# A vision tower of four images per core: order of GpSimd's work in image 0, and the slot of the class logits

### Which function is being tuned?

```python
h = L0_tok_ref(..., x, 256)                      # S4-like kernel: 256 tokens x 256 channels per image
h = concatenate([cls_tok, h], axis=1)            # class row in front: 257 rows
def attn(x):                                     # x = _layernorm(h)
    xn = ln_w * (x - mean) / sqrt(var + 1e-05) + ln_b
    q, k, v = xn @ Wq, *split(xn @ Wkv, 2)       # 16 heads of 64
    q, k = rmsnorm(q, q_gamma, 8.0), rmsnorm(k, k_gamma, 8.0)
    return softmax(q @ k.T) @ v @ Wo
h = h + attn(_layernorm(h))
h = h + ffn(_layernorm(h))                       # 64 groups of 16 relu units, gated sum, projection
```

### Which lines change?

In image 0 the keys of heads 8 to 15 are scaled in front slot 6, straight behind the root that they need, instead of slot 7; the affine of image 0 goes from slot 7, ahead of the scaling, to slot 10, behind the second query root. It gets a semaphore of its own, and the wait for the turning of image 1's rows counts image 1's affine alone. The class logits of images 0 to 2 are turned (`lc`) in slot 0 of the next front instead of slot -4, that is in attention slot 8 (9 in image 0) and not 4 (7 in image 0); their maximum, exponential and sum go from slots -4, -3, -2 to 0, 2, 3. Those of image 3 stay. The order in which front jobs take the two banks changes with it. No work is added or removed.

```diff
--- before.py
+++ after.py
@@ -914,7 +914,7 @@
                ("kt1", 4, "dve"), ("k10", 5, "act"), ("k11", 5, "act"), ("qt2", 6, "dve"), ("qt3", 6, "dve"),
                ("v10", 7, "dve"), ("rs1", 8, "dve"), ("v11", 8, "dve"), ("kt2", 9, "dve"), ("kt3", 10, "dve")]
 
-NEXT_FRONT = [("lc", -4, "act"), ("xt", -4, "dve"), ("k00", -3, "act"), ("k01", -2, "act"), ("qt0", 2, "dve"),
+NEXT_FRONT = [("xt", -4, "dve"), ("k00", -3, "act"), ("k01", -2, "act"), ("lc", 0, "act"), ("qt0", 2, "dve"),
               ("qt1", 3, "dve"), ("u", 3, "dve"), ("v00", 4, "dve"), ("rs0", 4, "dve"), ("v01", 5, "dve"),
               ("pc", 5, "dve"), ("kt0", 6, "dve"), ("k10", 6, "act"), ("xb", 7, "dve"), ("k11", 7, "act"),
               ("v10", 8, "dve"), ("kt1", 8, "dve"), ("qt2", 9, "dve"), ("qt3", 10, "dve"), ("v11", 11, "dve"),
@@ -927,13 +927,13 @@
 
 RK_SLOTS = [(0, 6)] + [(0, 9)] * (BATCHES - 1)
 RQ_SLOTS = [(2, 10)] + [(5, 12)] * (BATCHES - 1)
-SCALE_SLOTS = [(1, 7)] + [(3, 10)] * (BATCHES - 1)
+SCALE_SLOTS = [(1, 6)] + [(3, 10)] * (BATCHES - 1)
 
 LC_SLOTS = [10] + [11] * (BATCHES - 1) + [None]
-LC_MAX_SLOT, LC_EXP_SLOT, LC_SUM_SLOT = -4, -3, -2
+CLASS_STEPS = [(None,) * 3] + [(0, 2, 3)] * (BATCHES - 1) + [(-4, -3, -2)]
 
 STATS_SLOT, NORM_SLOT, AFFINE_SLOT = PRE_SLOTS = (-10, -7, -6)
-FIRST_AFFINE_SLOT = 7
+FIRST_AFFINE_SLOT = 10
 CLASS_SLOTS = {4: 2, 7: 3}
 
 FIRST_HEADS = 4
@@ -1289,7 +1289,7 @@
         inner = sb("inner", [P, P])
         g = two("g", [P, P])
 
-        names = ["first_rk_ready", "first_kn_ready", "first_rq_ready", "var_ready", "rstd_ready", "z_ready", "xn_ready", "front_ready",
+        names = ["first_rk_ready", "first_kn_ready", "first_rq_ready", "var_ready", "rstd_ready", "z_ready", "xn_ready", "first_xn_ready", "front_ready",
                  "front_copied_act", "front_copied_dve", "xnt_split", "square_ready", "square_summed", "qsquare_ready", "mean_ready", "rk_ready",
                  "rq_ready", "kn_ready", "lc_ready", "cmax_ready", "cse_ready", "cp_ready",
                  "pool_front_step", "front_step", "pre_step", "scores_ready", "nbias_ready", "exp_done",
@@ -1398,14 +1398,14 @@
                 if slot == AFFINE_SLOT and b.add:
 
                     wait(pool, s["z_ready"], b, TT, TT)
-                    affine(b)
-
-            def affine(b):
+                    affine(b, s["xn_ready"])
+
+            def affine(b, ready):
                 wn, bnn = (t[:, :].unsqueeze(1).to_broadcast([P, TT, DIM]) for t in (wt.ln_w, wt.ln_b))
                 xv = xn[b.parity][:, :, :]
                 step.did(pool.tensor_tensor(xv, xv, wn, ALU.mult))
                 step.settle()
-                pool.tensor_tensor(xv, xv, bnn, ALU.add).then_inc(s["xn_ready"], 1)
+                pool.tensor_tensor(xv, xv, bnn, ALU.add).then_inc(ready, 1)
 
             def root(b, half, which, dst, heads_of, ready):
 
@@ -1433,10 +1433,6 @@
                 root(b, 0, 1, rq[b.parity], second, s["rq_ready"])
 
             def front_work(b, slot):
-                if b.add == 0 and slot == FIRST_AFFINE_SLOT:
-
-                    front.wait_ready(pool, b, "xt")
-                    affine(b)
                 if b.add == 0 and slot == RQ_SLOTS[0][0]:
                     first_half(b)
                 for half in range(1 if b.add == 0 else 0, 2 if b.add < BATCHES else 0):
@@ -1451,6 +1447,10 @@
                             scale_keys(heads_of, t, s["kn_ready"])
                     if slot == RQ_SLOTS[b.add][half]:
                         root(b, half, 1, rq[b.parity], heads_of, s["rq_ready"])
+                if b.add == 0 and slot == FIRST_AFFINE_SLOT:
+
+                    front.wait_ready(pool, b, "xt")
+                    affine(b, s["first_xn_ready"])
 
             def back_work(b, slot):
                 if slot == NORM2_SLOTS[b.add] - 1:
@@ -1542,7 +1542,7 @@
                 if name == "xt":
 
                     if b.add:
-                        wait(pe, s["xn_ready"], b, 1, 1)
+                        wait(pe, s["xn_ready"], b, 1, 0)
                     else:
                         wait(pe, s["z_ready"], b, TT, TT)
                     for c in range(LC):
@@ -1610,7 +1610,10 @@
                 elif name == "xb":
 
                     front.wait_copied(pe, b, "pc")
-                    wait(pe, s["xn_ready"], own, 1, 1)
+                    if own.add:
+                        wait(pe, s["xn_ready"], own, 1, 0)
+                    else:
+                        pe.wait_ge(s["first_xn_ready"], 1)
                     for c in range(LC):
                         for t in range(TT):
                             last = mm(bank[:, c * HEADS:(c + 1) * HEADS], xn[par][:, t, c * P:(c + 1) * P],
@@ -1822,7 +1825,7 @@
                             bias=wt.b1[:, i:i + 1]).then_inc(s["relu_ready"], 1)
 
             def front_work(b, slot):
-                if slot == LC_EXP_SLOT and b.add > 0:
+                if slot == CLASS_STEPS[b.add][1]:
                     front_job(b, "lc")
                 for n in in_slot(FRONTS[b.add], slot):
                     if n in SPLIT or (b.add, n, "act") in FRONT_ORDER and n != "lc":
@@ -2021,13 +2024,13 @@
                     wait(dve, s["rk_ready"], b, 2, 2)
                     front.wait_copied(dve, b, "u")
                     tt(lc[:, :, :], rk[:, :, :], u[par][:, :, 0:HEADS], ALU.mult).then_inc(s["lc_ready"], 1)
-                if slot == LC_MAX_SLOT and b.add > 0:
+                if slot == CLASS_STEPS[b.add][0]:
 
                     front.wait_ready(dve, b, "lc")
                     fs.did(nc.vector.tensor_reduce(cm[:, :], front.bank(b, "lc")[0:HEADS, 0:SEQ], AX.X, ALU.max))
                     fs.settle()
                     ts(ncm[:, :], cm[:, :], wt.scc[:, 0:1], -1.0, ALU.max, ALU.mult).then_inc(s["cmax_ready"], 1)
-                if slot == LC_SUM_SLOT and b.add > 0:
+                if slot == CLASS_STEPS[b.add][2]:
 
                     wait(dve, s["cse_ready"], b + -1, 1, 1)
                     fs.did(tt(csum[:, :], cs[:, :], cse[:, :], ALU.add))
```

### What did one profiled run look like?

How to read it: one execution, slowest core, us unless ns; L and a number is a source line. 1 busy time by engine, 2 the same in 40 slices (tenths; PEclk the granted TensorE clock), 3 DMA queues, 4 the chain that set the end, 5 groups by cost and what they waited for, 6 DMA issues and landing times.

```text
span 343.8 us, 8286 instructions; the slowest of 8 cores (338.6 to 343.8 us)
## 1 busy us (share of the span) xinstructions
PE 280.8 (82%) x2923; PEld 201.8 (59%) x2923; DVE 268.6 (78%) x810; ACT 242.4 (71%) x618; POOL 202.5 (59%) x182
## 2 busy tenths in 40 slices
PE   2698175789886789887999987799998899989865
PEld 1698163355554467564777665466866577866522
DVE  5799998575975877996896799679767888755685
ACT  4799354054976698986777999676889998567323
POOL 7499992036599296497378649526763874352020
PEclk9999999998996799998999999699999989889978
DMA  7997022470242363324334232434452264264000
GB/s 161 251 318 225 0 71 73 56 52 3 63 61 61 65 91 86 72 63 77 68 72 93 63 78 48 92 34 91 92 96 61 65 94 92 63 124 94 0 31 31
DMA packets 76689, 28.63 MB, mean 83 GB/s; under 512 B 72404, under 2 KB 74712, under 8 KB 76520
## 3 DMA queue, kind: packets, MB, share of 16 engines
q1 hardware_dynamic: 76504, 28.07, 38.3%
q10 hardware_dynamic: 144, 0.03, 0.0%
HBM read 9.21 MB, written 2.10 MB: 33 GB/s over the span
## 4 chain that ended last, share of the span: by engine, by line
PE 33%; DVE 21%; ACT 17%; issue 11%; POOL 4%; SPq 1%; DMA 1%; DVEq 0%; ACTq 0%; POOLq 0%
PE bank L1561 7%; ACT i_e L1726 6%; PE bank L1637 5%; DVE i_scaled L1859 5%; ACT turning L1821 3%; PE bank L1503 3%; DVE i_g L2089 3%; PE bank L1576 3%; PE bank L1522 2%; PE bank L1585 2%; ACT i_kt L1776 2%; ACT i_qt L1771 1%; PE bank L515 1%; DVE i_bn L1845 1%; PE bank L1700 1%
## 5 line engine op out<-in xcount | busy, mean ns | idle before, releaser
L1472 POOL TENSOR_TENSOR k_w<-i_e,k_w 128x512 f16<-128x512 f32 x64 | 74.0, 1159 | 73.1 <-ACT k_w L1743 67.2
L1726 ACT ACTIVATE i_e<-bank,i_nb,i_rq 128x256 f32<-128x256 f32 x128 | 71.2, 566 | 9.6 <-DVE i_scaled L1859 9.5
L1859 DVE TENSOR_SCALAR_CACHE_REDUCE i_scaled<-bank,i_nrq,i_nru 128x256 f32<-128x256 f32 x128 | 64.0, 538 | 4.6 <-PE bank L1503 4.5
L1561 PE MATMUL bank<-k_w,i_xnt 128*128 128x512 f16 x192 | 51.5, 410 | 7.4 <-ACT i_ce L1790 5.1
L1743 ACT ACTIVATE k_w<-i_e 128x512 f16<-128x512 f32 x64 | 40.3, 629 | 1.5
L1522 PEld LDWEIGHTS bank<-i_v,k_w 128*128 128x128 f16 x768 | 30.4, 102 | 10.3 <-issue 8.5
L1561 PEld LDWEIGHTS bank<-k_w,i_xnt 128*128 128x128 f16 x192 | 18.4, 104 | 28.6 <-ACT i_ce L1790 5.9
L1522 PE MATMUL bank<-i_v,k_w 128*128 128x64 f16 x768 | 35.0, 199 | 0.0
L1637 PE MATMUL bank<-k_wo,d_w_t 128*128 128x256 f32 x128 | 32.0, 392 | 0.0
L1503 PE MATMUL bank<-i_kt,i_qt 64*128 64x256 f16 x384 | 28.9, 287 | 2.2 <-ACT i_e L1726 2.1
L1417 POOL TENSOR_TENSOR i_rk<-i_ss,k_half 128x16 f32<-128x16 f32 (+1 forms) x9 | 23.6, 2618 | 8.8 <-DVE i_ss L2018 8.7
(11 more groups left out here) (279 smaller groups left out, 639.6 us busy)
## 6 DMA issues: line engine op xcount, KB each, us to landing
k_w<-wkv SPq DMA_DIRECT2D x2, 1024.0 KB, 15.3
d_w_t<-wqk_t SPq DMA_DIRECT2D x1, 2048.0 KB, 23.8
k_w<-wq SPq DMA_DIRECT2D x1, 1024.0 KB, 9.2
k_wo<-wo SPq DMA_DIRECT2D x1, 1024.0 KB, 27.3
tokens<-turning SPq DMA_DIRECT2D x4, 256.0 KB, 2.1
k_w<-k_w SPq DMA_TRANSPOSE x64, 2.8
out<-x_all SPq DMA_DIRECT2D x4, 256.0 KB, 2.3
x_all<-tokens SPq DMA_DIRECT2D x16, 48.0 KB
```

Of the source, the lines that this page charges most:

```text
L1472: pool.tensor_tensor(lo, e[h % EXP_BUFS][:, :, :], hi, ALU.subtract).then_inc(s["plo_ready"], 1)
L1561: last = mm(bank[:, :], xnt16[:, i, c, t * P:(t + 1) * P], wt.w16[j][:, c, col:col + 512], start=(n == 0), stop=(n == 5))
L1726: run(e[h % EXP_BUFS][:, t, :], score_bank(b, h)[:, t * SEQ:(t + 1) * SEQ], ACT.Exp, scale=rq[b.parity][:, t, h:h + 1], bias=nb[:, t, h:h ...
L1859: ts(scaled[t][:, :], score_bank(b, h)[:, t * SEQ:(t + 1) * SEQ], nrq[:, t, h:h + 1], nru[:, t, h:h + 1], ALU.mult, ALU.min, accum_out=nb[ ...
```

### How long did it take before?

| | |
|---|---|
| time, 3 runs | 347.26 us median (346.77 to 349.34) |
| profiled execution | 345.64 us; span of its slowest core 343.8 us |
| spans of the 8 cores | 338.6 to 343.8 us |
| busy share PE, DVE, ACT, POOL | 82%, 78%, 71%, 59% |
| chain that ended last: PE, DVE, ACT, issue, POOL | 33%, 21%, 17%, 11%, 4% |
| granted TensorE clock, 98 to 106, 106 to 118, 118 to 130 us | 1.00, 0.57, 1.00 |
| same, 130 to 145, 145 to 162, 162 to 180 us | 1.00, 0.90, 1.00 |
| a key or value projection (six matmuls, L1561) from 99.38 us, from 113.55 us, from 157.93 us | 1.46, 2.74, 2.74 us |
| transposing DMA of one head's probabilities, issue to landing | 2.8 us median |

### What was predicted before the run?

No single engine was taken to bound the stretch; the chain changes hands between engines' fixed lists. 347.3 - 2.5 - 1.5 - 0.5 = 342.8, with some given back 343.3 us; range 340.0 to 347.3.

### Did it help?

Slower: a run takes 0.85% more time than it did.

The changed kernel takes 349.86 us (median; 348.25 to 354.74), the kernel before in the same comparison 347.24 us (344.84 to 351.23). The ratio is 1.0085, 95% interval 1.0055 to 1.0115: 0.85% slower, about 3 us, where 343.3 us had been forecast. (In the comparison some executions in which one die ran slower are left out of the ratio, but not of the medians.) The profiled execution took 349.84 us against 345.64 us.

A forecast was written before the change was run, and what follows sets the result against it.

The forecast's parts named there:

- GpSimd's new order in image 0: Image 0, GpSimd: TensorE's 3.36 us wait for scaled second keys goes, about 2.5 us on head 3's probabilities comes; 2.5 us gained.
- The bank that the class exponential emptied: Next image's first key projection, waiting 5.1 us in three images for that bank, gains about 0.5 us in each, 1.5 us.
- The moved steps have a slot or more of slack where they go: Moved steps in their new slots: claimed a slot or more of slack there; no cost of its own in the sum.
- The clock: TensorE's low clock after the old gaps (six matmuls 2.74 us, not 1.46) may lift in some; 0.5 us gained.
- The way to the other side: Late probabilities of heads 3 and 6 starve value matmuls; logits' steps hold query jobs at slots 10 and 11: 348.5 us.

### Why was the prediction wrong?

The main cause of the measured outcome, 0.85% slower: the four small VectorE operations that sum the class exponentials were moved to directly ahead of the copy of the next image's second query pair. TensorE's next value projection waits for that copy to empty its bank; it waited 4.8 us in three images where it had waited 0.5, and in or behind the longest wait, 2.6 us in image 0, its clock fell to the lower level. With those four operations put behind the copy and nothing else changed, the ratio to the kernel before went from 1.0085 (1.0055 to 1.0115) to 0.9957 (0.9917 to 0.9997).

Point by point:

- **GpSimd's new order in image 0: right in the waits, with a part of the gain that was not forecast.** The forecast was that the 3.36 us wait for the second keys (those of heads 8 to 15) goes, that one of about 2.5 us on the turned probabilities of head 3 comes, and that 2.5 us are gained since all else is then ready. The wait that came is 2.77 us and the stretch between the scores of heads 6 and 8 fell from 9.41 to 6.17 us. That half of the change alone measured 0.9858 (0.9751 to 0.9964). But part of the 3.2 us is clock, which the forecast had not counted here: TensorE was at the lower level for 4.6 us of this stretch before and for 0.8 us after (means of the cores). The affine at the end of its slot cost nothing that the trace shows.
- **The bank that the class exponential emptied: right in mechanism, the sizes off.** The waits of 5.1 us went and were replaced by 3.1 us on the split of the turned rows. 0.5 us for each image was forecast. Image 0 gained nothing: between the scores of heads 8 and 12, where its wait was, it took 15.30 us instead of 14.36, and with GpSimd's new order alone 14.32, so this loss comes with the logits' move. Image 1 gained 0.6 us. Image 2 gained 2.3, helped by the clock, which was low for 3.3 us between heads 4 and 8 instead of 5.5 (means). With the sum behind the copies it was low there for 6.8 us and the gain was 1.0, so the 2.3 cannot be counted on.
- **"The moved steps have a slot or more of slack where they go": this is the step that failed.** It asked only whether the moved steps would be done when their own results are needed, and they are. It did not ask what stands behind them in VectorE's list. The copy behind them had no slack: before the change TensorE already waited 0.53 us for it in image 0. After it the waits were 2.64, 1.00 and 1.16 us in the three images, for which the forecast had no term. The logits' move alone, with GpSimd's order as before, measured 1.0100 (1.0047 to 1.0153).
- **The sum's length had no term.** Where it stood in image 0 it took 0.77 us; in the new place 2.13 us, while GpSimd scaled keys next to it (from 123.59 us for 2.04 us). At 0.77 us the wait would have been about 1.3 us, not 2.6 (an estimate: 2.64 less the 1.36 that were added).
- **The clock: wrong sign on balance.** 0.5 us were forecast to come back behind the old gaps, and some did. But in image 0 the new wait cost the clock: the stretch between the scores of heads 12 and 14 grew from 8.15 to 13.36 us, and with the wait filled with spare matmuls the delay stayed and the stretch took 9.69. So 3.7 of the 5.2 us lost there are matmuls at 1.2 GHz (granted clock 0.53 from 130 to 142 us on the slowest core). The price differs between cores that all waited 2.6 us: the stretch took from 11.0 us, where the clock came back soon, to 14.9 us, where it stayed low from about 124 to 141 us. The slowest core sets the time.
- **The way to the other side.** The prediction's case for a slower kernel, 348.5 us, had two parts: late probabilities from GpSimd that starve the value matmuls, and the logits' steps holding the query jobs at slots 10 and 11. The first did not come true (GpSimd's new order alone is a gain); the second is what happened. But it gave slower by over 1% only 0.06; the measured 0.85% lies just inside "within 1%" (0.41), but outside the range, which ended at 347.3 us.

Open: in image 2 the scores of head 12 come 1.3 us later after those of head 10 in every kernel with the logits moved (9.0 against 7.7 us), wherever the sum stands. TensorE waits there 1.30 us for VectorE's addition behind the output projection. Two things are new ahead of it: the class maximum (0.41 and 0.20 us), and a small addition, `i_den`, that took 0.91 us instead of 0.16; it began while GpSimd multiplied and ended with it (240.79 and 240.77 us). That the maximum sets off both was not tried alone. Open too is the 0.9 us between heads 8 and 12 of image 0.

### What carries over to other kernels?

When an operation is moved within an in-order engine's list, its own deadline is half of the question; the other half is the first operation behind its new place, and whether another engine already waits for that one. A copy that empties a bank for TensorE, with a wait of even 0.5 us behind it, has no slack: put small bookkeeping behind it, not ahead, and then look at the next such copy too. Price the move by what the operation takes beside its new neighbours, and price a new gap on TensorE by the matmuls behind it at the lower clock.

### What did the runs show of the hardware?

- VectorE operations on 16 partitions took several times longer while GpSimd ran a multiplication between two SBUF tensors: `i_pcc`, one element a partition with two SBUF inputs, 0.15 us with GpSimd idle (kernel before) and 0.71 us beside it (changed kernel; 1.03 with the sum put behind the copies), and `i_cp`, 256 elements a partition, 0.33 and 1.21 us (1.43). GpSimd's scaling of 128x512 took 1.02 us a piece there, its usual time. The Trainium skill, page "SBUF — State Buffer", section "Who interferes with whom", says that a VectorE instruction with two SBUF inputs contends with a GpSimd instruction that reads SBUF, and the one that comes second is blocked until the first is done; for `i_pcc` the trace agrees: it took 0.71 us against 0.15 and ended at 124.65 us, as the first of GpSimd's two pieces did (124.64). `i_csum`, which began at 123.58 us, just ahead of that piece (123.59), took 0.14 us.
- The same gap on TensorE had unequal consequences: 2.6 us of waiting for the query copy on every core of the changed kernel, and with it a low clock of some 3 us on two cores, 7 on two, 10 and 14 on one each, and 17 on two. On core 0 the clock fell at 124.3 us, half a microsecond into the wait. With that wait filled by eleven spare matmuls no core has a low clock between 124 and 145 us.
